# Half of the first MLP product ahead of the projection back, in every layer step on TensorE

## The diff under test

In PE's loop the first four pieces of `fc` of chunk n-3 are made before `back` of chunk n-2. The loops of the other engines are as they were, and so are all semaphore values.

```diff
@@ -553,11 +553,11 @@
                 if on(n):
                     qkv(n, 4)
                     qkv(n, 5)
-                if on(n - 2):
-                    back(n - 2)
                 if on(n - 3):
                     for f in range(FC // 2):
                         fc(n, f)
+                if on(n - 2):
+                    back(n - 2)
                 if on(n + 1):
                     t1(n + 1)
                 if n == 0:
```

## What the kernel has to compute

```python
def _layer(x, p):
    ...
    x = x + _attention(_layernorm(x, ln1w, ln1b), aw, ab, pw, pb)
    h = _layernorm(x, ln2w, ln2b)
    h = jax.nn.gelu(h @ fw + fb, approximate=False) @ mw + mb
    return x + h

def _attention(x, aw, ab, pw, pb):
    qkv = (x @ aw + ab)...                       # 256 -> 768
    qk = _hamilton(_to_quaternion(q), _to_quaternion(k))
    qkv_p = _hamilton(qk, _to_quaternion(v))     # elementwise, token by token and with its predecessor
    ...                                          # a filter over heads and positions, made real and separable
    return a.reshape(B, S, E) @ pw + pb
```

## Baseline

| what | value |
|---|---|
| time, median of 3 runs | 2469.48 us (2466.6 to 2469.97) |
| the profiled execution's own time | 2464.72 us |
| its span | 2462.9 us |
| PE busy | 2161.2 us, 88% of the span |
| DVE busy | 1679.6 us, 68% |
| POOL busy | 1462.1 us, 59% |
| ACT busy | 1266.0 us, 51% |
| 1000 to 1060 us: PE busy, DVE busy, granted clock | 58.24 us, 53.17 us, 1.00 |

### Profiler output for the unedited kernel

The page is one execution under the profiler, slowest core; times in us unless marked ns, Lnnn a source line. Parts: engine busy times, 40 slices in busy tenths (PEclk is TensorE's granted clock), DMA queues, the critical chain, the costliest instruction groups (busy, mean ns, idle before and its releaser), DMA issues. The chain is left out here.

```text
span 2462.9 us, 30113 instructions
## 1 busy us (share of the span) xinstructions
PE 2161.2 (88%) x8896; PEld 1575.0 (64%) x8897; DVE 1679.6 (68%) x2812; ACT 1266.0 (51%) x2187; POOL 1462.1 (59%) x1133
## 2 busy tenths in 40 slices
PE   4567999999999999999999999887159998499998
PEld 2235677677667667767767776776148887267665
DVE  3688898988899898888888988842225666222222
ACT  4445665665665666566666566333035664133332
POOL 2786778777877876887886787743324665211111
PEclk9769999999999999999999999988569999699999
DMA  5311112113112112211212111140323111511110
GB/s 158 95 57 35 43 43 65 44 35 95 35 43 67 41 43 69 60 35 56 60 35 77 50 46 43 37 142 31 70 62 128 49 62 62 207 45 49 51 49 23
DMA packets 113319, 153.62 MB, mean 62 GB/s; under 512 B 31467, under 2 KB 70143, under 8 KB 112640
## 3 DMA queue, kind: packets, MB, share of 16 engines
q1 hardware_dynamic: 104480, 126.71, 17.4%
q0 software_dynamic: 8704, 25.28, 2.8%
HBM read 82.37 MB, written 25.56 MB: 44 GB/s over the span
## 5 line engine op out<-in xcount | busy, mean ns | idle before, releaser
L496 PE MATMUL bank<-mp_w,hid 128*128 128x256 f32 x2048 | 454.8, 380 | 0.0
L413 PE MATMUL bank<-xt,at_w 128*128 128x512 f32 x768 | 379.6, 634 | 55.1 <-DVE cosv L925 52.5
L496 PEld LDWEIGHTS bank<-mp_w,hid 128*128 128x128 f32 x2048 | 390.8, 191 | 55.1
L1059 DVE TENSOR_TENSOR double<-double,tu 128x1024 f32<-128x1024 f32 x320 | 391.9, 1225 | 15.3 <-DVE double L1059 1.8
L413 PEld LDWEIGHTS bank<-xt,at_w 128*128 128x128 f32 x768 | 148.5, 201 | 244.0 <-issue 144.1
L614 ACT ACTIVATE cosv<-bank,bt 128x512 f32<-128x512 f32 x192 | 130.7, 681 | 309.4 <-PE bank L413 296.6
L645 ACT ACTIVATE hid<-bank,fcb 128x512 f32<-128x512 f32 x256 | 172.9, 688 | 140.2 <-PE bank L476 139.8
L474 PE MATMUL bank<-xt_hi,fc_hi 128*128 128x512 f32 x512 | 216.4, 423 | 29.8 <-ACT hid L645 23.1
L1750 POOL DMA_INDIRECT out<-last,toki x39 | 38.0, 975 | 275.6 <-DVE last L1971 267.0
L476 PE MATMUL bank<-xt_hi,fc_lo 128*128 128x512 f32 x512 | 201.2, 393 | 0.0
L475 PE MATMUL bank<-xt_lo,fc_hi 128*128 128x512 f32 x512 | 200.9, 392 | 0.0
(11 more groups left out here) (235 smaller groups left out, 4792.8 us busy)
## 6 DMA issues: line engine op xcount, KB each, us to landing
rol<-ring SPq DMA_DIRECT2D x96, 448.0 KB, 3.4
filt<-c_filter SPq DMA_DIRECT2D x32, 512.0 KB, 4.0
w_all<-L_ffn_W SPq DMA_DIRECT2D x8, 1024.0 KB, 6.4
w_all<-L_ffn_W POOLq DMA_DIRECT2D x8, 1024.0 KB, 7.3
rol<-ring SPq DMA_DIRECT2D x192, 32.0 KB, 3.0
in<-order SPq DMA_DIRECT2D x39, 130.0 KB, 2.1
last<-order SPq DMA_DIRECT2D x39, 129.0 KB, 2.1
last<-order SPq DMA_DIRECT2D x39, 128.0 KB, 2.1
```

The source lines that it names most:

```text
L413: mm = pe.matmul(C[i % 2], at_w[:, k, j, P * e:P * e + P], xt1[:, k, :], start=(k == 0), stop=(k == EH - 1))
L496: mm = pe.matmul(D[b][:, t * E:(t + 1) * E], hid[:, f, at:at + P], mp_w[:, f, :], start=False, stop=(t == 1 and f == FC - 1))
L1059: V.tensor_tensor(o, i0, i1, f).then_inc(s["ham_step"], 1)
```

## On the chip

Change in run time: +7.2%.

The change makes the kernel slower by more than was forecast: 2647.68 us (2643.48 to 2649.24) against 2469.39 us, a ratio of 1.072 with a 95% interval of 1.0704 to 1.0736. The forecast was 2600 us with a range up to 2622; the way was right, the size was not: 178 us instead of 130.

What follows compares the result with a forecast made beforehand. PE, busy 99% in slice after slice, was taken to set the layer steps' time. 4.5 us in each of 29 steps, 130 us, added to 2469.5 gave 2600 us, 8 times in 10 between 2572 and 2622.

Steps and rivals of the forecast that it cites:

- The main cause: Layer steps: back's 4.0 us of D-bank work covered the emptying of two C banks; put first, fc 0 and fc 1 wait.
- the size of these waits: PE ahead of fc: 2.6 us idle before fc 0, another 1.0 us before fc 1, in each step.
- the late turn: Next chunk's t1: starts at about 1030.3 instead of 1025.80, as DVE's second addition, 0.68 us, comes behind back.
- an idle PE touches nothing but its own time: PE in layer steps: granted clock already full, so idling gets nothing back; standstill is paid, with no clock loss counted.
- the rest of the step keeps its places: Step after the turn: DVE stands still about as long, so relative places hold, DVE's 3 us slack before step end untouched.

## Review

### Why the prediction was right in its way and wrong in its size

**The main cause stands: the projection back covered a wait, and the changed order lays the wait bare.** The first two products of the MLP use the two PSUM banks that the last two products of q, k and v have just filled, and can't start until ScalarE and DVE have emptied them. The 4 us of the projection back, which uses other banks, filled that time. Put behind four MLP products, it leaves PE idle for 2.73 us ahead of the first, which did not wait before, and for 1.16 us ahead of the second, which waited 0.23 us, and its own 4 us come on top later. These waits, with a shorter one ahead of the turn of the next chunk, are most of the 144 us that are left of the 178 when the clock is kept full (below). Two runs show it from both sides. With the projection's products left out of the old order the kernel was 12 us slower (2481.94 us), not 100 us faster: they cost next to nothing there. With only the first of the MLP products put ahead, 2551.14 us were measured, with 2.73 us of wait ahead of it and none ahead of the second.

**Right: the size of these waits, and the late turn.** The prediction had 2.6 and 1.0 us of idle time and a turn of the next chunk some 0.8 us behind the end of the projection, since DVE must first add the projection's output to x. The trace shows 2.73, 1.16 and 0.87 us. It put the change at 4.5 us a step; at full clock a step went from 46.9 to 51.8 us, 4.9.

**Wrong: that an idle PE touches nothing but its own time.** The prediction read the full granted clock of the kernel before as "an idle PE gets nothing back from it" and took every product at its old speed. It put the loss of clock behind a new standstill at nothing; that the clock was full where PE hardly stood still is no reason for that. In 14 of 26 steps in the middle of the layers the granted clock is at the lower of its two levels, 1.2 instead of 2.4 GHz, for some 6.8 us, beginning about 1 to 1.5 us behind the end of the 2.73 us wait; the products of the first MLP product start 0.43 us apart instead of 0.23, and the step is 2.3 to 2.6 us longer. With unused products put into the two idle stretches, and the MLP products no earlier for it, 2614.06 us were measured, against 2647.68 without the filling; the MLP products ran at full clock in all 26 steps, and so 33.6 us of the 178 are the clock's. The Trainium skill, "TensorE: Matmul & The Clock Gate", section "Part 1: The HAM clock gate", says that a monitor sets PE's clock by how busy PE has lately been; the filled kernel agrees, with a granted clock of 1.00 over a step where the changed kernel has 0.94 in a slow one.

**Wrong in a small term: that the rest of the step keeps its places.** The wait ahead of the fourth product of q, k and v grew from 0.37 to 0.87 us a step. It hangs on DVE's first subtraction of the step (`double<-tm,tp`), which reads two operands from SBUF and writes PSUM. Its duration was 1.87 us in a step of the kernel before, 2.35 in one of the changed kernel, and 2.96 us with two MLP products ahead of the projection, and the wait was 0.37, 0.87 and 1.5 us. The rows of the kernel before:

```profile
958.51 1.22 DVE L1059 TENSOR_TENSOR double<-tm,tp 128x1024 f32<-128x1024 f32 x1
...
1189.99 2.36 POOL L784 TENSOR_TENSOR tu<-cosv,rol 128x1024 f32<-128x1024 f32 x1
1191.56 1.87 DVE L1059 TENSOR_TENSOR double<-tm,tp 128x1024 f32<-128x1024 f32 x1
```

And of the changed kernel:

```profile
1102.95 2.38 POOL L784 TENSOR_TENSOR tu<-cosv,rol 128x1024 f32<-128x1024 f32 x1
1104.08 2.35 DVE L1059 TENSOR_TENSOR double<-tm,tp 128x1024 f32<-128x1024 f32 x1
```

In every step of the layers, in the traces of all six kernels, in which a POOL product runs when this subtraction starts, it ends 1.09 us behind the end of that product, within 0.01 us. Where none runs (at 958.51, in the first step of a layer) it takes 1.22 us, and DVE operations of the same size with one operand in PSUM take 1.22 us even while a POOL product runs. So what the change moved is the phase between DVE and POOL. No run was made to test this on its own. The Trainium skill, "SBUF — State Buffer", section "SBUF: two separate sides", has it that a DVE operation with two SBUF inputs and a GpSimd operation that reads SBUF use one port pair by lock and that the later one stands still; these rows agree.

**The sum.** 4.9 us in 29 steps are 142 us, and with the unused products the kernel took 144 us more than the kernel before; 33.6 us of clock make it 178. The prediction had 130: some 14 us of the error are the longer wait ahead of the fourth product of q, k and v and smaller differences, 34 us are the clock. That term alone put the time outside the range.

What stays open is why the clock falls in one step and not in the next, which has the same waits: the traces show it with 2.73 and 1.16 us in both kinds of step. With only one MLP product ahead of the projection, and so only the 2.73 us standstill, 17 of 26 steps had a stretch at half clock, of some 3.4 us. With two MLP products ahead of the projection only 4 of 26 steps had a long stretch at half clock, at 2598.83 us, with standstills of the same 2.73 and 1.16 us.

### What to carry to other kernels

Work that stands between a producer and a consumer of the same bank may be free: before it is moved, look at what the engine would wait for in its place, with the ends of the passes that empty the bank (here 2.5 and 5.5 us behind the last product). Where a change makes a TensorE that was busy nearly all the time stand for two or three microseconds per step, add a term for the clock behind the standstill, and let the range reach as far. A run that fills the gap with unused products tells the two apart without moving anything else.

### What the runs showed of the hardware that was not expected

- Less work made the kernel slower: without the 16 instructions of the projection in each step it took 2481.94 instead of 2469.99 us. Its steps at full clock took 46.3 to 47.1 us (46.9 with the projection), but behind the idle time in their place the clock fell to half in 16 of 26 steps.
- More work made it faster: 14 unused instructions of 128x256 products per step took the changed kernel from 2647.68 to 2614.06 us.
- A standstill of 2.73 us, with one of 1.16 us behind it, once per step of some 52 us brought PE to half clock, but not in every step: 14 of 26 in the changed kernel, with the mean granted clock of the step at 0.94 in such a one and 1.00 in its neighbour.
- A DVE subtraction of 128x1024 with both operands in SBUF took 1.22 us where no POOL product ran and up to 3.06 us in the middle of the layers where one did; it ended 1.1 us behind that product each time.
